# Two issuing queues and an uneven column cut for the last output tile of an adapter feed-forward kernel

## The chip, the cores and the metric

One Trainium2 chip, one core. The metric is the device time of one execution in microseconds. The time before is the median of three runs; a profile shows one more execution with every instruction's time.

## The reference

The input x has 8 x 128 = 1024 tokens of 512 numbers. Two layers are computed, each a dense product plus a gated low-rank part of 8 experts with 16 ranks each (128 columns together), and x is added at the end:

```
# layer 1 ("cond")
base1  = x @ W.T
logits = x @ Wr.T + 5 * one_hot(itok)           # 8 experts
gates  = softmax over the top 2, zero elsewhere
y      = base1 + 2 * ((x @ A1.T) * gates) @ B1.T
# layer 2 ("ffn")
base2  = y @ W_base.T + b_base
adapted = softmax(y @ W_gate.T) - sigmoid(y @ W_thr.T + b_thr) / 8
weights = max(adapted, 0) / sum
out    = x + base2 + 2 * ((y @ A2.T) * weights) @ B2.T
```

Everything is float32.

## The kernel before

The two layers are folded. F is the product of W and M2T (M2T holds layer 2's narrow matrices and its W_base) with the identity added in, so that x @ F gives x + base2 without its low-rank parts. Every float32 operand of a large product is split into a high and a low part of type float32r, and each product is made of three matmuls (high by high, high by low, low by high).

Tokens go in T = 8 tiles of P = 128, the contraction in K = 4 chunks of 128. In order of time PE computes F, then the narrow columns of x @ F for all tiles, G (the route of layer 1's adapter to the output), and then the output tiles. Output tile t lies in one bank of PSUM, 128 x 512: 12 matmuls of its x part (K x 3, `x_part`), later 6 matmuls of its low-rank parts (`lora`: 3 with hgT and G, 3 with hwT and B2T). VectorE adds the bias b_sb and writes the tile into out_sb, which lies in the memory of xT_sb, so the profile names it xT_sb. SyncE's queue stores each tile when out_set says that it is there.

The order at the end is written out by hand, engine by engine. PE: x parts of tiles 0 to 6, lora of tiles 0 to 3, then the x parts of the two column halves of the last tile (`out_x_half`, L521), lora of tiles 4 to 6, lora of the two halves (L565). The halves are HALF = 256 columns each and lie in banks 1 and 4 (HALF_BANK); bank 4 was tile 0's, so the second waits for tile 0's addition. VectorE: `out_sum` (L732) for tiles 0 to 6, then one addition for each half (L758). SyncE: a loop for tiles 0 to 5 (L229), tile 6 (L231), then for each half a wait on out_set and a store of 128 rows of 256 columns (L235), and at last a wait until all nine stores have landed. ScalarE issues no transfer; its last instruction is the high part of hwT for the second group of tiles (`hwT_high(1)`). GpSimd has no part in the end.

```python
            for h in range(2):
                half = slice(h * HALF, (h + 1) * HALF)
                sp.wait_ge(out_set, T + h)
                sp.dma_start(out_tiles[T - 1, :, half], out_sb[:, T - 1, half]).then_inc(stored, 16)

            sp.wait_ge(stored, 16 * (T + 1))
```

Of the kernel before, what the change touches and what calls it, by code (L numbers as in the profile page):

```python
# [33 lines left out]
P = 128  # L34
# [11 lines left out]
def adaln_ffn_kernel(nc, xT, itok, W, M1T, M2T, B1, B2T, b_base, b_thr, out):  # L46
    CHUNKS, _, K, CT = xT.shape
    _, Q, D = W.shape
    O = out.shape[1]
# [5 lines left out]
    T = CHUNKS * CT // P  # L55
# [5 lines left out]
    NX = N1 + N2  # L61
# [8 lines left out]
    out_tiles = out.rearrange("(t p) o -> t p o", p=P)  # L70
# [5 lines left out]
    with ctx:  # L76
# [13 lines left out]
        b_sb = sb("b_sb", [P, O])  # L90
# [51 lines left out]
        out_sb = xT_sb[:, :, :].rearrange("p k n -> p (k n)").rearrange("p (t o) -> p t o", o=O)  # L142
# [4 lines left out]
        G_BANK = [2, 3]  # L147
        Y2_BANK = [0, 1]
        OUT_BANK = [4, 5, 6, 7, 2, 3, 0]
        HALF = O // 2  # L150
        HALF_BANK = [1, OUT_BANK[0]]


        ld_m1, ld_b1, ld_b2, ld_b, ld_bthr, ld_itok = map(sem, (
# [5 lines left out]
        stored = sem("stored")  # L160
# [42 lines left out]
        @block.sync  # L203
        def _(sp):
            def load_m2_part(q, i):
                a, b = PART[i]
                sp.dma_start(M2T_sb[:, q, a:b], M2T_rows[q, :, a:b]).then_inc(ld_m2[q][i], 16)

            load_m2_part(0, 0)
            for h, (a, b) in enumerate(W_HALF):  # L210
                sp.dma_start(W_sb[:, 0, a:b], W_rows[0, :, a:b]).then_inc(ld_w_half[h], 16)
            load_m2_part(0, 1)
            for q in range(1, Q):
                sp.dma_start(W_sb[:, q, :], W_rows[q]).then_inc(ld_w[q - 1], 16)
                for i in range(2):
                    load_m2_part(q, i)
            sp.dma_start(xT_sb[:, :, chunk_tok(0)], xT[0]).then_inc(ld_x[0], 16)
            sp.dma_start(M1T_sb[:, :, :], M1T).then_inc(ld_m1, 16)
            for c in range(1, CHUNKS):
                sp.dma_start(xT_sb[:, :, chunk_tok(c)], xT[c]).then_inc(ld_x[c], 16)  # L220
            sp.dma_start(B1_sb[:, :, :], B1_rows).then_inc(ld_b1, 16)
            sp.dma_start(itok_sb[:, :], itok.broadcast_to([P, T])).then_inc(ld_itok, 16)
            sp.dma_start(bthr_sb[:, :], b_thr.broadcast_to([P, 1])).then_inc(ld_bthr, 16)
            sp.dma_start(B2T_sb[:, :], B2T).then_inc(ld_b2, 16)
            sp.dma_start(b_sb[:, :], b_base.broadcast_to([P, O])).then_inc(ld_b, 16)

            with sp.Fori(0, T - 2) as t:
                sp.wait_ge(out_set, t + 1)
                sp.dma_start(out_tiles[bass.ds(t, 1)], out_sb[:, bass.ds(t, 1), :]).then_inc(stored, 16)  # L229
            sp.wait_ge(out_set, T - 1)  # L230
            sp.dma_start(out_tiles[T - 2], out_sb[:, T - 2, :]).then_inc(stored, 16)  # L231
            for h in range(2):
                half = slice(h * HALF, (h + 1) * HALF)
                sp.wait_ge(out_set, T + h)
                sp.dma_start(out_tiles[T - 1, :, half], out_sb[:, T - 1, half]).then_inc(stored, 16)  # L235

            sp.wait_ge(stored, 16 * (T + 1))


        @block.gpsimd  # L240
# [41 lines left out]
        @block.scalar  # L282
        def _(act):
            nc.scalar.preload_act_table(ACT.Exp)

            def copy(dst, src):

                return nc.scalar.copy(dst, src)  # L288

            for q in range(Q):  # L290
                for i, (a, b) in enumerate(PART):
                    act.wait_ge(ld_m2[q][i], 16)
                    copy(M2T_hi[:, q, a:b], M2T_sb[:, q, a:b]).then_inc(m2_hi, 1)
            def x_high(c):
                act.wait_ge(ld_x[c], 16)
                copy(xT_hi[:, :, chunk_tok(c)], xT_sb[:, :, chunk_tok(c)]).then_inc(x_hi, 1)

            x_high(0)
            act.wait_ge(ld_m1, 16)
            copy(F_hi[:, :, 0:N1], M1T_sb[:, :, :]).then_inc(m1_hi, 1)  # L300
            x_high(1)

            def f_part(i, k):

                a, b = PART[i]
                act.wait_ge(f_mm, i * K + k + 1)
                copy(F_hi[:, k, N1 + a:N1 + b], bank[F_BANK[i][k]][:, 0:b - a]).then_inc(f_hi, 1)

            for k in range(K):
                f_part(0, k)  # L310
            x_high(2)

            def xn_copy(t):

                act.wait_ge(xn_mm, t + 1)
                copy(xn[:, t, :], bank[XN_BANK[t % 2]][:, 0:NX]).then_inc(xn_sc, 1)

            def hgT_high(g):

                act.wait_ge(hg_on_act, len(ON_ACT) * (g + 1))  # L320
                act.wait_ge(hg_on_pool, len(ON_POOL) * (g + 1))
                copy(hgT_hi[:, group_tok(g)], hgT[:, group_tok(g)]).then_inc(hg_hi, 1)

            def move_hg(g, blocks):

                act.wait_ge(hg_sq_set, g + 1)
                for a, b in blocks:
                    copy(square(hgT, g, a, b), turned_square(hg_sq, g, a, b)).then_inc(hg_on_act, 1)

            def move_hw(g, blocks):  # L330

                act.wait_ge(hw_sq_set, g + 1)
                for a, b in blocks:
                    copy(square(hwT, g, a, b), turned_square(hw_sq, g, a, b)).then_inc(hw_on_act, 1)

            def exp_gap(g):

                act.wait_ge(gap_set, g + 1)
                nc.scalar.activation(egap[:, g * GROUP:(g + 1) * GROUP], gap[:, g * GROUP:(g + 1) * GROUP],
                                     ACT.Exp).then_inc(exp1, 1)  # L340

            def exp_shifted(g):

                act.wait_ge(shift_set, 2 * (g + 1))
                nc.scalar.activation(ex[:, g * GROUP:(g + 1) * GROUP, :], shifted[:, g * GROUP:(g + 1) * GROUP, :],
                                     ACT.Exp).then_inc(exp2, 1)

            def hwT_high(g):

                act.wait_ge(hw_on_act, len(ON_ACT) * (g + 1))  # L350
                act.wait_ge(hw_on_pool, len(ON_POOL) * (g + 1))
                copy(hwT_hi[:, group_tok(g)], hwT[:, group_tok(g)]).then_inc(hw_hi, 1)

            for t in range(GROUP):
                f_part(1, t)
                xn_copy(t)
                if t == 1:
                    x_high(3)
            exp_gap(0)

            act.wait_ge(g_mm, 1)
            copy(G_narrow[:, :], bank[G_BANK[0]][:, 0:N2]).then_inc(gn_sc, 1)
            copy(G_hi[:, 0:CUT - N2], bank[G_BANK[0]][:, N2:CUT]).then_inc(g_hi, 1)
            act.wait_ge(g_mm, 2)
            copy(G_hi[:, CUT - N2:O], bank[G_BANK[1]][:, 0:N2 + O - CUT]).then_inc(g_hi, 1)
            xn_copy(GROUP)
            xn_copy(GROUP + 1)
            move_hg(0, ON_ACT[:QUARTERS])
            xn_copy(GROUP + 2)
            move_hg(0, ON_ACT[QUARTERS:2 * QUARTERS])  # L370
            xn_copy(GROUP + 3)
            move_hg(0, ON_ACT[2 * QUARTERS:])
            hgT_high(0)
            exp_gap(1)
            move_hg(1, ON_ACT[:2 * QUARTERS])
            exp_shifted(0)
            move_hg(1, ON_ACT[2 * QUARTERS:])
            hgT_high(1)
            move_hw(0, ON_ACT[:2 * QUARTERS])
            exp_shifted(1)  # L380
            move_hw(0, ON_ACT[2 * QUARTERS:])
            hwT_high(0)
            move_hw(1, ON_ACT)
            hwT_high(1)


        @block.tensor
        def _(pe):
# [110 lines left out]
            def x_part(dst, t, cols):  # L499
                terms = []  # L500
                for k in range(K):
                    terms += three(xT_hi[:, k, tok(t)], xT_lo[:, k, tok(t)], F_hi[:, k, cols], F_lo[:, k, cols])
                product(dst, terms, last=False)
# [11 lines left out]
            def out_x_half(h):  # L515

                if h == 0:
                    pe.wait_ge(y2_set, T // PAIR)
                else:
                    pe.wait_ge(out_set, 1)  # L520
                x_part(bank[HALF_BANK[h]][:, 0:HALF], T - 1, slice(NX + h * HALF, NX + (h + 1) * HALF))  # L521

            def lora(dst, t, cols):

# [37 lines left out]
            for t in range(GROUP, T - 1):  # L562
                out_lora(t)
            for h in range(2):
                lora(bank[HALF_BANK[h]][:, 0:HALF], T - 1, slice(h * HALF, (h + 1) * HALF))  # L565


        @block.vector
        def _(dve):
# [183 lines left out]
            for t in range(1, T - 1):  # L753
                out_sum(t)
            for h in range(2):
                half = slice(h * HALF, (h + 1) * HALF)
                dve.wait_ge(out_mm, T + h)
                nc.vector.tensor_tensor(out_sb[:, T - 1, half], bank[HALF_BANK[h]][:, 0:HALF], b_sb[:, half],  # L758
                                        ALU.add).then_inc(out_set, 1)


# [48 lines left out]
```

## Time and profile before

| what | value |
| --- | --- |
| median of three runs | 74.52 us (74.11 to 74.58) |
| the profiled execution's own time | 74.3 us |
| its span, first to last instruction | 72.5 us |
| PE (matmul) busy | 69.1 us, 95% |
| DVE (VectorE) busy | 44.8 us, 62% |
| ACT (ScalarE) busy | 33.6 us, 46% |
| POOL (GpSimd) busy | 10.6 us, 15% |
| written to the output | 2.10 MB |

The span is what the profile shows; some 1.8 us of the execution's time lie around it. PE and PEld are TensorE's matmuls and weight loads, which overlap; the ends of matmuls are modelled, so the distance between two starts tells their pace better than their duration. SPq is SyncE's own queue, where the instructions that issue transfers stand; they aren't counted as busy. L521 is line 521 of the kernel before.

### The profile page before, as it was taken

To read this page: it belongs to the slowest core of one execution; us is meant where nothing else is said; L and a number is where in the kernel's file an instruction comes from. 1 tells how busy PE (TensorE), PEld (TensorE's weight loads), DVE (VectorE), ACT (ScalarE), POOL (GpSimd) and SP (SyncE) were. 2 spreads that over 40 slices of the span, in tenths; PEclk is the share of its full clock that TensorE was granted. 3 is DMA by queue.
4 is the path that set the end of the run, shared out by engine and by line. 5 is a ranking of instruction groups with operands and counts; after the bars stand their busy time and mean duration, and the time that the engine had idled before them with its cause. 6 is when DMAs were issued, how large, how long until landed. Compare 5 with 4: busy or idle time off the path is not lost.

```text
span 72.5 us, 1211 instructions
## 1 busy us (share of the span) xinstructions
PE 69.1 (95%) x412; PEld 62.5 (86%) x412; DVE 44.8 (62%) x126; ACT 33.6 (46%) x89; POOL 10.6 (15%) x27
## 2 busy tenths in 40 slices
PE   5999999999999999999999999999999999999950
PEld 5589999999999999999868888888888888998840
DVE  2175998097910998894088995897793256303560
ACT  5322452668747610728991089649918950000000
POOL 2200000000399200006000060033008000000000
PEclk9999999999999999999999999999999999999999
DMA  0798999999500000000000000000000022720374
GB/s 3 230 294 236 359 338 368 381 350 312 193 6 0 0 0 0 0 14 0 0 5 0 0 0 0 0 0 0 0 0 0 9 111 92 270 106 0 146 270 163
DMA packets 6533, 7.71 MB, mean 106 GB/s; under 512 B 768, under 2 KB 4864, under 8 KB 6528
## 3 DMA queue, kind: packets, MB, share of 16 engines
q1 hardware_dynamic: 6528, 7.65, 31.8%
q8 instruction: 3, 0.05, 0.3%
q14 instruction: 2, 0.02, 0.1%
HBM read 5.55 MB, written 2.10 MB: 105 GB/s over the span
## 4 chain that ended last, share of the span: by engine, by line
PE 95%; DVE 1%; issue 0%
PE bank L392 67%; PE bank L407 21%; PE bank L495 3%; PE bank L414 2%; PE bank L402 2%; DVE xT_sb L758 1%
## 5 line engine op out<-in xcount | busy, mean ns | idle before, releaser
L392 PE MATMUL bank<-F_hi,xT_hi 128*128 128x274 f32 (+2 forms) x68 | 22.6, 332 | 0.0
L392 PE MATMUL bank<-F_lo,xT_hi 128*128 128x274 f32 (+2 forms) x68 | 22.4, 330 | 0.0
L392 PE MATMUL bank<-F_hi,xT_lo 128*128 128x274 f32 (+2 forms) x68 | 22.4, 329 | 0.0
L392 PEld LDWEIGHTS bank<-F_hi,xT_lo 128*128 128x128 f32 x68 | 12.8, 188 | 1.1
L392 PEld LDWEIGHTS bank<-F_hi,xT_hi 128*128 128x128 f32 x68 | 12.8, 188 | 1.0
L392 PEld LDWEIGHTS bank<-F_lo,xT_hi 128*128 128x128 f32 x68 | 12.8, 188 | 1.0
L732 DVE TENSOR_TENSOR xT_sb<-bank,b_sb 128x512 f32<-128x512 f32 x7 | 4.7, 689 | 8.0 <-PE bank L392 8.0
L407 PE MATMUL bank<-M2T_hi,W_lo 128*128 128x240 f32 (+1 forms) x32 | 9.3, 317 | 0.0
L288 ACT COPY hgT<-W_sb 32x128 f32<-32x128 f32 x24 | 7.1, 297 | 4.5 <-DVE W_sb L671 4.0
L288 ACT COPY M2T_sb<-W_sb 32x128 f32<-32x128 f32 x24 | 7.1, 297 | 3.8 <-DVE W_sb L671 3.2
L407 PE MATMUL bank<-M2T_lo,W_hi 128*128 128x240 f32 (+1 forms) x32 | 8.8, 320 | 0.0
L580 DVE TENSOR_TENSOR xT_lo<-xT_sb,xT_hi 128x1024 fp32r<-128x1024 f32 x4 | 5.3, 1337 | 5.5 <-ACT xT_hi L288 5.5
L407 PE MATMUL bank<-M2T_hi,W_hi 128*128 128x240 f32 (+1 forms) x32 | 6.6, 325 | 0.0
L288 ACT CAST M2T_hi<-M2T_sb 128x240 fp32r<-128x240 f32 (+1 forms) x8 | 3.7, 465 | 5.7 <-DMA M2T_sb<-in_M2T_dram 5.4
L407 PEld LDWEIGHTS bank<-M2T_lo,W_hi 128*128 128x128 f32 x32 | 6.1, 198 | 0.0
L407 PEld LDWEIGHTS bank<-M2T_hi,W_lo 128*128 128x128 f32 x32 | 6.1, 197 | 0.0
L407 PEld LDWEIGHTS bank<-M2T_hi,W_hi 128*128 128x128 f32 x32 | 5.2, 198 | 0.7 <-ACT M2T_hi L288 0.7
L288 ACT CAST xT_hi<-xT_sb 128x1024 fp32r<-128x1024 f32 x4 | 4.2, 1058 | 2.6 <-DMA xT_sb<-in_xT_dram 2.6
L392 PE MATMUL bank<-W_hi,hgT_hi 128*128 128x512 f32 (+1 forms) x18 | 5.1, 366 | 0.0
L392 PE MATMUL bank<-W_hi,hwT_hi 128*128 128x512 f32 (+1 forms) x18 | 5.1, 366 | 0.0
L288 ACT COPY xn<-bank 128x274 f32<-128x274 f32 x8 | 3.1, 391 | 3.8 <-PE bank L392 3.7
L269 POOL COPY hgT<-W_sb 32x128 f32<-32x128 f32 x8 | 2.3, 290 | 16.7 <-DVE W_sb L671 16.4
(89 smaller groups left out, 93.4 us busy)
## 6 DMA issues: line engine op xcount, KB each, us to landing
xT_sb<-in_xT_dram SPq DMA_DIRECT2D x4, 512.0 KB, 7.8
out_dram<-xT_sb SPq DMA_DIRECT2D x7, 256.0 KB, 2.0
M2T_sb<-in_M2T_dram SPq DMA_DIRECT2D x4, 205.0 KB, 4.3
W_sb<-in_W_dram SPq DMA_DIRECT2D x3, 256.0 KB, 4.4
M2T_sb<-in_M2T_dram SPq DMA_DIRECT2D x4, 120.0 KB, 4.0
M1T_sb<-in_M1T_dram SPq DMA_DIRECT2D x1, 272.0 KB, 6.5
W_sb<-in_W_dram SPq DMA_DIRECT2D x2, 128.0 KB, 2.3
B_sb<-in_B_dram SPq DMA_DIRECT2D x1, 256.0 KB, 8.8
```

What stands on the lines that cost most here:

```text
L269: nc.gpsimd.tensor_copy(square(hgT, g, a, b), turned_square(hg_sq, g, a, b)).then_inc(hg_on_pool, 1)
L288: return nc.scalar.copy(dst, src)
L392: mm = nc.tensor.matmul(dst, lhsT, rhs, start=first and n == 0, stop=last and n == len(terms) - 1)
L402: nc.tensor.matmul(bank[0][:, 0:P], ones, ones, start=True, stop=True)
L407: return nc.tensor.matmul(bank[F_BANK[i][k]][:, 0:b - a], W_part[:, q, k * P:(k + 1) * P], M2T_part[:, q, a:b], start=first, stop=last)
L414: return nc.tensor.matmul(bank[F_BANK[i][k]][:, 0:b - a], shifted_ident[:, WIDE:WIDE + P], shifted_ident[:, from_col:from_col + b - a], st ...
L495: last = nc.tensor.matmul(bank[Y2_BANK[j % 2]][:, i * N2:(i + 1) * N2], hgT[:, tok(PAIR * j + i)], G_narrow[:, :], start=True, stop=True)
L580: return nc.vector.tensor_tensor(lo, whole, hi.bitcast(F32), ALU.subtract)
L732: nc.vector.tensor_tensor(out_sb[:, t, :], bank[OUT_BANK[t]][:, :], b_sb[:, :], ALU.add).then_inc(out_set, 1)
L758: nc.vector.tensor_tensor(out_sb[:, T - 1, half], bank[HALF_BANK[h]][:, 0:HALF], b_sb[:, half], ALU.add).then_inc(out_set, 1)
```

## The change

The last tile's two column pieces are cut at column 288 (LAST_CUT): 288 and 224 columns, in place of 256 and 256. That holds for PE's x part and lora, for VectorE's addition and for the stores. Each piece's store is cut in two by rows: SyncE's queue stores partitions 0 to 63 and ScalarE's queue partitions 64 to 127, each after its own wait on out_set. There are eleven stores instead of nine, and the last wait counts them. Banks, the order of the matmuls and all else stay.

```diff
-        HALF = O // 2
+        LAST_CUT = [0, 288, O]
         HALF_BANK = [1, OUT_BANK[0]]
+
+        def half_of(h):
+            return bank[HALF_BANK[h]][:, 0:LAST_CUT[h + 1] - LAST_CUT[h]]
...
             for h in range(2):
-                half = slice(h * HALF, (h + 1) * HALF)
+                half = slice(LAST_CUT[h], LAST_CUT[h + 1])
                 sp.wait_ge(out_set, T + h)
-                sp.dma_start(out_tiles[T - 1, :, half], out_sb[:, T - 1, half]).then_inc(stored, 16)
-
-            sp.wait_ge(stored, 16 * (T + 1))
+                sp.dma_start(out_tiles[T - 1, 0:P // 2, half], out_sb[0:P // 2, T - 1, half]).then_inc(stored, 16)
+
+            sp.wait_ge(stored, 16 * (T + 3))
...
             hwT_high(1)
+            for h in range(2):
+                half = slice(LAST_CUT[h], LAST_CUT[h + 1])
+                act.wait_ge(out_set, T + h)
+                act.dma_start(out_tiles[T - 1, P // 2:P, half], out_sb[P // 2:P, T - 1, half]).then_inc(stored, 16)
...
-                x_part(bank[HALF_BANK[h]][:, 0:HALF], T - 1, slice(NX + h * HALF, NX + (h + 1) * HALF))
+                x_part(half_of(h), T - 1, slice(NX + LAST_CUT[h], NX + LAST_CUT[h + 1]))
...
-                lora(bank[HALF_BANK[h]][:, 0:HALF], T - 1, slice(h * HALF, (h + 1) * HALF))
+                lora(half_of(h), T - 1, slice(LAST_CUT[h], LAST_CUT[h + 1]))
...
-                half = slice(h * HALF, (h + 1) * HALF)
+                half = slice(LAST_CUT[h], LAST_CUT[h + 1])
                 dve.wait_ge(out_mm, T + h)
-                nc.vector.tensor_tensor(out_sb[:, T - 1, half], bank[HALF_BANK[h]][:, 0:HALF], b_sb[:, half],
+                nc.vector.tensor_tensor(out_sb[:, T - 1, half], half_of(h), b_sb[:, half],
                                         ALU.add).then_inc(out_set, 1)
```

## Rows read from the trace of the kernel before

**Rows 1.** The first page: span, busy time, granted clock, chain by engine

```profile
span 72.5 us, 1211 instructions
PE 69.1 (95%) x412; PEld 62.5 (86%) x412; DVE 44.8 (62%) x126; ACT 33.6 (46%) x89; POOL 10.6 (15%) x27
...
PEclk9999999999999999999999999999999999999999
...
PE 95%; DVE 1%; issue 0%
```

**Rows 2.** Chain of waits in order of time, its end: start, us, what

```profile
47.88 22.05 PE bank L392 x114
69.93 0.02 issue
69.96 0.42 DVE xT_sb L758
```

**Rows 3.** Timeline of the end: start us, duration us, engine, line, operation

```profile
68.92 0.28 PE L392 MATMUL bank<-W_hi,hwT_lo 128*128 128x256 f32 x1
...
69.24 0.42 DVE L758 TENSOR_TENSOR xT_sb<-bank,b_sb 128x256 f32<-128x256 f32 x1
69.25 0.36 SPq L231 DMA_DIRECT2D out_dram<-xT_sb  x1
...
69.64 0.28 PE L392 MATMUL bank<-W_hi,hwT_lo 128*128 128x256 f32 x1
69.69 0.39 SPq L235 DMA_DIRECT2D out_dram<-xT_sb  x1
69.96 0.42 DVE L758 TENSOR_TENSOR xT_sb<-bank,b_sb 128x256 f32<-128x256 f32 x1 [0.29 <-PE bank L392]
...
70.41 0.34 SPq L235 DMA_DIRECT2D out_dram<-xT_sb  x1
```

**Rows 4.** The DMA queue's own waits: total us, times, longest

```profile
SPq L76 <- DMA out_dram<-xT_sb: 1.4, 1, 1.4
```

**Rows 5.** Instructions of L235 and of the block's end, L76

```profile
L235 SPq DMA_DIRECT2D out_dram<-xT_sb x2: 340/363/386, 69.7 to 70.4; - x2
...
DMA to landing us min/median/max: 1.7/1.9/2.0
...
L76 SPq COMPARE_BRANCH  x1: 38/38/38, 72.1 to 72.1; - x1
...
L76 SPq EVENT_SEMAPHORE  x1: 17/17/17, 72.5 to 72.5; - x1
```

**Rows 6.** DMA view of 69 to 72.5 us, 40 slices of 0.0875 us

```profile
DMA  9999995100004899999999998569985000000000
GB/s 374 398 374 398 374 374 211 24 0 0 0 0 164 328 374 374 374 374 374 398 328 293 363 339 281 164 234 363 363 304 176 24 0 0 0 0 0 0 0 0
```

**Rows 7.** Timeline of PE: first and last start of runs of one width

```profile
12.92 0.27 PE L407 MATMUL bank<-M2T_lo,W_hi 128*128 128x240 f32 x1
...
13.70 0.28 PE L407 MATMUL bank<-M2T_hi,W_lo 128*128 128x240 f32 x1
...
28.57 0.29 PE L392 MATMUL bank<-F_hi,xT_hi 128*128 128x274 f32 x1
...
34.53 0.28 PE L392 MATMUL bank<-F_hi,xT_lo 128*128 128x274 f32 x1
34.65 0.39 PE L392 MATMUL bank<-F_hi,xT_hi 128*128 128x512 f32 x1
...
37.14 0.39 PE L392 MATMUL bank<-F_hi,xT_lo 128*128 128x512 f32 x1
...
61.35 0.28 PE L392 MATMUL bank<-F_hi,xT_hi 128*128 128x256 f32 x1
...
64.10 0.28 PE L392 MATMUL bank<-F_hi,xT_lo 128*128 128x256 f32 x1
```

**Rows 8.** Groups by line and form on VectorE, 57 to 72.5 us

```profile
L732 DVE TENSOR_TENSOR xT_sb<-bank,b_sb 128x512 f32<-128x512 f32 x7 | 4.7, 689 | 8.0 <-PE bank L392 8.0
L758 DVE TENSOR_TENSOR xT_sb<-bank,b_sb 128x256 f32<-128x256 f32 x2 | 0.8, 425 | 0.3 <-PE bank L392 0.3
```

**Rows 9.** Timeline of SyncE's queue: issues of loads

```profile
6.87 0.66 SPq L217 DMA_DIRECT2D xT_sb<-in_xT_dram  x1
...
12.65 1.58 SPq L222 DMA_DIRECT2D itok_sb<-in_itok_dram  x1
...
15.22 0.43 SPq L225 DMA_DIRECT2D b_sb<-in_b_base_dram  x1
```

**Rows 10.** Timeline of ScalarE, its last instruction

```profile
58.37 0.62 ACT L288 CAST hwT_hi<-M2T_sb 128x512 fp32r<-128x512 f32 x1
```

**Rows 11.** DMA view of 0 to 3 us, issues with median us to landing

```profile
M2T_sb<-in_M2T_dram SPq DMA_DIRECT2D x1, 120.0 KB, 2.1
```

## The prediction

> **What bounds the kernel now.** I read the first page, then the chain of waits, then the timeline of the last four microseconds, and last the DMA queue's own waits and transfers. The page shows one engine filled from the start to two and a half microseconds before the end: PE is busy for 69.1 us of a span of 72.5 us, and the chain that ended last is 95% PE [rows 1]. In order of time that chain is matmuls to 69.93 us and then one VectorE addition, 69.96 to 70.38 us [rows 2]. Nothing of the change touches the first 61 us, so what is to be priced is the last tile's PE work (L521 and L565) and the tail behind it.
>
> The tail, one step after the other [rows 3]: the last matmul starts at 69.64 and ends at 69.92; VectorE starts the second column piece at 69.96 and ends at 70.38; SyncE's queue issues that piece's store from 70.41 to 70.75. Then it waits 1.4 us for the transfer [rows 4], which lands 1.7 us after its issue began (the shorter of the two pieces' times, 1.7 and 2.0 us), at 72.1 us; the block's end takes the rest to 72.5 us [rows 5]. So from the last matmul to the end there are 72.5 - 69.92 = 2.6 us, of which 0.42 is arithmetic and 1.7 is one store of 128 KB. That is all that a change of the last stores and pieces can work on, and 1.3 of the 1.7 us passes after the issue has ended.
>
> The transfer itself, in slices of 0.0875 us [rows 6]: data of the stores issued at 69.25 (tile 6) and 69.69 (first piece) moves from about 70.05 us on, at about 374 GB/s, with a dip at the 26th slice (71.19 to 71.28 us, 164 GB/s); from there the last piece's data runs to about 71.73 us. The six slices behind the dip hold (234+363+363+304+176+24) x 0.0875 = 128 KB. So the last store's own movement is about 0.45 us; before it 0.86 us pass from the start of its issue to its first bytes, and behind it 0.37 us to the landing. The two fixed parts are nearly three quarters of the 1.7.
>
> **The change, part by part.**
>
> *TensorE's pieces, 256+256 to 288+224 columns.* 12 x-part and 6 lora matmuls for each piece, 36 in all, on the path. The pace is the distance between starts [rows 7]: 240 columns 0.78/7 = 0.111 us, 256 columns 2.75/23 = 0.120, 274 columns 5.96/47 = 0.127, 512 columns 2.49/11 = 0.226. From 274 to 512 a column adds 0.419 ns. 288 columns lie between measured rows: 0.127 + 14 x 0.00042 = 0.133. 224 columns are below the smallest one measured in this form. On the line it is 0.120 - 32 x 0.00042 = 0.106; from above, a floor by the weight loads could hold it at the pace of 240 (0.111) or, at worst, of 256 (0.120). Sums of 18 of each: before 36 x 0.120 = 4.31 us; after 4.30 on the line, 4.39 with 240's pace, 4.54 with 256's. I take the line, 0.00, because 240 columns still came faster than 256 by 0.008 for 16 columns, which shows no floor yet. Bounds 0 and +0.23 us. The granted clock is full all the way [rows 1] and the order of the matmuls is the same, so I see no reason for a change there.
>
> *VectorE's last piece.* 512 columns take 689 ns and 256 take 425 [rows 8], so a column costs 264/256 = 1.03 ns, and 224 columns take 392: -0.03 us on the path. The first piece grows to 458 ns and comes later: its matmuls end 6 x 0.013 = 0.08 after the 69.20 us of before, VectorE starts at 69.32 and is done at 69.78, still 0.18 us before it is wanted at 69.96. The larger first piece is hidden in that gap; past 0.18 us it would push the last piece by the excess.
>
> *The stores.* Two stores of 128 rows of 1 KB become four of 64 rows, two with rows of 1152 bytes and two of 896. SyncE's queue issues its half of the first piece at about 69.81 to 70.20 (0.39 us as in rows 3) and is free when the last piece is ready at 69.92 + 0.04 + 0.39 = 70.35, so the issue of the last piece is not queued behind it (0.15 us of slack). Its own issue: 0.34 us for 128 rows. With 64 rows nothing in the trace is the same; below, it could halve to 0.17; above, stay 0.34. Two rows tell how much of an issue depends on rows: the load of xT's first chunk has 4 rows for each of 128 partitions, 512 in all, and takes 0.66 us, that of the bias 128 rows and 0.43 [rows 9], so 384 rows make 0.23 us and 64 rows 0.04. I take -0.04.
>
> *The bytes.* 112 KB instead of 128 KB in the last piece, at the pace of the 0.45 us: -0.05 us. Bounds 0 (if time goes by rows, which stay 128) and -0.05; I take -0.03. The split into two halves does not cut this: the share of busy DMA engines is full in the slices before the dip and near full behind it [rows 6], so the 16 engines are what moves the bytes from one queue already. "Two transfers to disjoint partition halves: Don't bother", says the Trainium skill (DMA: Bandwidth & Descriptors, Rules for kernel authors), since both queues use the same 16 engines; by that rule the split gives only the sequencer's time, the 0.04 us above, and the sum does not move. The same page (How a descriptor splits into AXI transactions) has every transaction start at a 256-byte boundary: rows of 896 bytes that start at byte 1152 then cost as many beats of 32 bytes, 32, as rows of 1024 that start on a boundary; by that the -0.03 would be 0.
>
> *ScalarE's issues.* ScalarE's last instruction ends at 58.99 us [rows 10], so the added waits have nothing queued behind them but the block's end, which it used to reach eleven microseconds early. No row shows an issue by ScalarE. Nearest above nothing are SyncE's 0.34 to 0.39 us for these same tiles; far end 1.58 us, the issue of itok's load with a full queue ahead of it [rows 9]. I take SyncE's value, as the queue is empty: ScalarE issues at 69.81 and 70.38, beside SyncE. With 0.66 us (the longest issue without a stall, row xT) the second would begin at 69.81 + 0.66 = 70.47, end at 71.13, and land 1.7 - 0.34 = 1.36 later at 72.49: 0.4 us after the 72.1 of before. A first transfer on a queue that has not yet run can be late too; SyncE's own first one (120 KB, with nothing ahead) landed after 2.1 us [rows 11], but ScalarE's first one is the early piece, which has more than half a microsecond in hand over the last.
>
> The semaphore count, 16 x (T + 3) for six, one and four stores, is met by all eleven; the last wait is as long as the later of the two queues. The added instructions and the wider wait cost nothing before it.
>
> Sum: 0.00 (PE) - 0.03 (VectorE) - 0.04 (issue) - 0.03 (bytes) + 0 (ScalarE) = -0.10 us. Made against the profiled execution, whose span is 72.5 us with 1.8 us around it (74.3 us): 74.2 us. That execution lies 0.2 us under the median of the runs, 74.52 us, so the median goes to 74.4 us.
>
> **The rivals.**
>
> 1. *ScalarE's issue is longer than SyncE's.* Its second store is then the last to land. For it: this engine issues nothing in the trace, and its two issues stand in a row, so an extra x counts twice. Against: nothing else runs on it. At 0.66 us each the median becomes 74.5 + 0.4 = 74.9 us. It decides for slower by over 1% (0.75 us) from 69.81 + 2x + 1.36 = 72.85, x = 0.84 us; at 1.58 us the landing is 74.33 and the time 76.7 us. This is the case on the other side.
>
> 2. *The 224 columns don't run faster than 256.* Then 0.23 us goes onto PE's path, less the 0.10 of gains: 74.65 us. Against: the 240-column row. For: the weight load of 128 rows stays the same whatever the columns.
>
> 3. *The split does halve the fixed part of the issue.* -0.17 in place of -0.04, and with the full -0.05 by bytes: 74.3 us. Against: four times the rows (512 against 128) cost only half as much again [rows 9], so most of an issue is a fixed part.
>
> 4. *It changes nothing at all.* Rows set the pace of the transfer, the issue is fixed, and the two queues' packets interleave with a loss that eats VectorE's 0.03: 74.5 us.
>
> **How the numbers follow.** This kernel's measurement can tell about 1% (0.75 us) from no change. Forecast and cases next to it (-0.10, with rivals 3 and 4 at -0.25 and 0): 0.48 + 0.07 + 0.20. Rival 2: 0.05. Rival 1 up to 0.84 us an issue: 0.11; past it: 0.05. For something that the rows give no hint of, 0.02 is left on each side. All but that and the last part of rival 1 lies within 1%: same 0.48 + 0.07 + 0.20 + 0.05 + 0.11 = 0.91, slower 0.05 + 0.02 = 0.07, faster 0.02, because the whole removable part of the tail (0.03 + 0.17 + 0.05 = 0.25 us) is under 0.75. The range: the runs of before spread from 74.11 to 74.58 by themselves; down, 74.11 less 0.1 is 74.0; up, rival 1 at 0.66 us gives 74.9.
>
> **What would show it.** In the changed kernel's profile: distances of 0.133 and 0.106 us between matmul starts of 288 and 224 columns; the last matmul's end within 0.02 us of 69.92; VectorE's last piece near 392 ns and its first ending before the last may start; two issues at the same moment, about 70.38 us, on SyncE's and ScalarE's queues, each at 0.30 to 0.40 us; a last landing near 72.0 us; a span of 72.4 us. The forecast is wrong if ScalarE's issue is well over 0.4 us, if its transfer starts later than SyncE's beside it, or if the time around the span is no longer 1.8 us because a second queue is in use.

## The result, and the profile after

The changed kernel takes 75.12 us, median of 21 runs (74.45 to 75.85), against 74.52 us for the kernel before in as many (74.04 to 74.94). The ratio is 1.008, with a 95% interval of 1.006 to 1.010: slower by 0.6 us, and above the predicted range of 74.0 to 74.9 us. Some executions fall in a slower state of the chip, so ratios here and below compare fast ones alone, each with the kernel before on the same chip, and can differ a little from the quotient of two medians. The profiled execution took 75.5 us with a span of 73.7 us, so the time around the span is 1.8 us as before.

The page and the chain of waits of the changed kernel:

```profile
span 73.7 us, 1213 instructions
...
PE 68.9 (93%) x412; PEld 62.4 (85%) x412; DVE 45.6 (62%) x126; ACT 33.6 (46%) x89; POOL 10.7 (15%) x27
...
q1 hardware_dynamic: 6400, 7.51, 30.9%
q10 hardware_dynamic: 160, 0.13, 0.7%
...
PE 87%; DMA 5%; SPq 2%; ACT 1%; DVE 1%; issue 0%
```

A span 1.2 us longer is not the change's doing alone. In this execution the start of the chain goes through a load of M2T (DMA 5%) where that of before had PE work [rows 1], and the last matmul starts at 70.27 us instead of 69.64. Loads at the start vary from execution to execution. In a second profile of the same kernel, taken later, the last matmul starts at 69.52 us and the span is 72.9 us, with the same tail. So the measure used from here on is the tail: the end of the span less the start of the last matmul. It was 72.5 - 69.64 = 2.9 us before [rows 1, 3]; it is 73.7 - 70.27 = 3.4 us after, and 72.9 - 69.52 = 3.4 us in the second profile.

The timeline of the end, changed kernel:

```profile
69.85 0.36 SPq L235 DMA_DIRECT2D out_dram<-xT_sb  x1
69.92 0.46 DVE L766 TENSOR_TENSOR xT_sb<-bank,b_sb 128x288 f32<-128x288 f32 x1
...
70.27 0.27 PE L400 MATMUL bank<-W_hi,hwT_lo 128*128 128x224 f32 x1
70.41 0.55 SPq L239 DMA_DIRECT2D out_dram<-xT_sb  x1
70.41 0.58 ACTq L392 DMA_DIRECT2D out_dram<-xT_sb  x1
70.58 0.39 DVE L766 TENSOR_TENSOR xT_sb<-bank,b_sb 128x224 f32<-128x224 f32 x1 [0.20 <-PE bank L400]
...
71.00 0.59 SPq L239 DMA_DIRECT2D out_dram<-xT_sb  x1
```

VectorE does what was forecast: the first piece ends at 70.38, 0.2 us before the last may start, and the last takes 0.39 us instead of 0.42. But each issue is now 0.55 to 0.59 us long on SyncE's queue, where 128 rows took 0.34 to 0.39 [rows 3]. ScalarE's are longer still, and its stores land 2.3 us after their issues began, where the last store of before landed after 1.7 [rows 5]. Instructions of the two lines of stores and of the block's end (min/median/max in ns), and the longest-lasting wait of the store queue:

```profile
L239 SPq DMA_DIRECT2D out_dram<-xT_sb x2: 551/573/595, 70.4 to 71.0; - x2
...
L392 ACTq DMA_DIRECT2D out_dram<-xT_sb x2: 578/710/842, 70.4 to 71.0; - x2
...
DMA to landing us min/median/max: 2.3/2.3/2.3
...
L76 SPq COMPARE_BRANCH  x1: 38/38/38, 73.3 to 73.3; - x1
...
SPq L76 <- DMA out_dram<-xT_sb: 1.7, 1, 1.7
```

The last store of ScalarE begins its issue at 71.0 and lands at 73.3 us; nothing but that wait stands at the end. Where its 2.3 us go, the DMA queues show in the second profile of the changed kernel, where the last pair of issues begins at 70.25 and 70.28. Packets, MB and share of 16 engines in 71.5 to 71.85 us, then in 71.85 to 72.3 us (q1 is SyncE's queue, q10 ScalarE's):

```profile
q1 hardware_dynamic: 76, 0.06, 56.2%
q10 hardware_dynamic: 23, 0.01, 12.4%
...
q10 hardware_dynamic: 71, 0.05, 41.4%
q1 hardware_dynamic: 4, 0.00, 0.9%
```

and the DMA view of 69 to 73.5 us of that profile, slices of 0.1125 us:

```profile
GB/s 455 328 382 328 37 0 0 0 146 346 455 346 364 455 201 18 82 184 225 226 338 195 142 231 199 215 215 72 8 0 0 0 0 0 0 0 0 0 0 0
```

The last 112 KB are the six slices behind the dip of 142 GB/s and the end of the dip's own: from about 71.5 us, 1.25 us after SyncE's issue began (0.86 before [rows 6]), to about 72.15. Two shorter windows tell the halves apart, 71.6 to 71.79 us and 71.92 to 72.3 us:

```profile
q1 hardware_dynamic: 50, 0.04, 75.1%
q10 hardware_dynamic: 1, 0.00, 0.3%
...
q10 hardware_dynamic: 55, 0.04, 35.8%
```

SyncE's 56 KB move from about 71.5 to 71.9 us, and ScalarE's from about 71.8 to 72.2, although the two issues began 0.03 us apart. The halves are moved nearly one after the other, and each takes about 0.4 us for itself. Together they take 0.65 us for 112 KB, where 128 KB in one store took 0.45.

### The profile page after: what moved, and what is told of

Its sections match the earlier page's. It is cut to its first block, busy times and chain, and to the rows that moved or that the text cites. A ratio compares the mean times of both kernels' runs of the same rounds, so it can differ in the third digit from the quotient of the medians.

```text
span 73.7 us, 1213 instructions
## 1 busy us (share of the span) xinstructions
PE 68.9 (93%) x412; PEld 62.4 (85%) x412; DVE 45.6 (62%) x126; ACT 33.6 (46%) x89; POOL 10.7 (15%) x27
## 4 chain that ended last, share of the span: by engine, by line
PE 87%; DMA 5%; SPq 2%; ACT 1%; DVE 1%; issue 0%
PE bank L400 66%; PE bank L415 18%; DMA M2T_sb<-in_M2T_dram 5%; PE bank L503 3%; SPq L215 1%; ACT M2T_hi L292 1%; SPq L211 1%; DVE xT_sb L766 1%
## 5 line engine op out<-in xcount | busy, mean ns | idle before, releaser
L400 PE MATMUL bank<-F_hi,xT_hi 128*128 128x274 f32 (+3 forms) x68 | 22.6, 333 | 0.0
L400 PE MATMUL bank<-F_lo,xT_hi 128*128 128x274 f32 (+3 forms) x68 | 22.4, 330 | 0.0
L400 PE MATMUL bank<-F_hi,xT_lo 128*128 128x274 f32 (+3 forms) x68 | 22.4, 330 | 0.0
L588 DVE TENSOR_TENSOR xT_lo<-xT_sb,xT_hi 128x1024 fp32r<-128x1024 f32 x4 | 6.0, 1500 | 4.7 <-ACT xT_hi L292 4.7
L400 PE MATMUL bank<-W_hi,hwT_hi 128*128 128x512 f32 (+2 forms) x18 | 5.1, 366 | 0.0
L400 PE MATMUL bank<-W_hi,hgT_hi 128*128 128x512 f32 (+2 forms) x18 | 5.1, 366 | 0.0
L588 DVE TENSOR_TENSOR M2T_lo<-M2T_sb,M2T_hi 128x240 fp32r<-128x240 f32 (+1 forms) x8 | 4.0, 494 | 1.5 <-ACT M2T_hi L292 1.5
```

The costliest lines, as they stand in the source:

```text
L400: mm = nc.tensor.matmul(dst, lhsT, rhs, start=first and n == 0, stop=last and n == len(terms) - 1)
L588: return nc.vector.tensor_tensor(lo, whole, hi.bitcast(F32), ALU.subtract)
```

## The experiments

Four theories were on trial. **A**: two queues that issue at one moment slow each other. **B**: rows of 1152 and 896 bytes move slowly, as they don't begin and end on 256-byte boundaries. **C**: a store of part of the 128 rows is slow by itself, on whatever queue. **D**: ScalarE's queue is slower than SyncE's. C1 to C5 are finer forms of C, each explained in the expectation that uses it. The diffs are against the changed kernel. Where a run has fewer stores, its last wait counts fewer; those lines are left out.

| kernel | ratio to before (95%) | last matmul's start to end of span, us | issues of the last piece, us |
| --- | --- | --- | --- |
| before | 1 | 2.9 | 0.34 |
| changed, again | 1.010 (1.006 to 1.015) | 3.4 | 0.59, 0.84 |
| cut only | 1.000 (0.997 to 1.003) | 2.8 | 0.34 |
| split only | 1.007 (1.004 to 1.011) | 3.4 | 0.51, 0.75 |
| halves on one queue | 1.020 (1.016 to 1.024) | 4.4 | 0.59, 0.60 |
| 80 and 48 rows, one queue | 1.010 (1.006 to 1.014) | 3.5 | 0.42, 0.42 |
| split by columns | 1.003 (1.000 to 1.005) | 3.0 | 0.34, 0.37 |
| last piece on ScalarE | 1.000 (0.997 to 1.004) | 2.9 | 0.37 |
| only last piece split | 1.007 (1.003 to 1.011) | 3.4 | 0.55, 0.58 |
| every second row | 1.006 (1.002 to 1.010) | 3.3 | 0.51, 0.75 |
| 96 and 32 rows | 1.006 (1.002 to 1.009) | 3.2 | 0.34, 0.38 |
| 112 and 16 rows | 1.004 (1.001 to 1.008) | 3.2 | 0.34, 0.38 |
| cut at 384 | 1.012 (1.007 to 1.016) | 2.8 | 0.43 |

**The changed kernel again.**

> The changed kernel as it is, as the reference point on this chip. Both theories expect what was seen once: from the last matmul's end to the end of the span 3.1 us (2.6 before), the two issues at one moment 0.55 to 0.84 us each, a ratio to the kernel before of 1.006 to 1.010.

75.07 us against 74.45 for the kernel before on that chip; issues as in the first profile to a few ns (551 and 594, 578 and 841). The tail is a property of the kernel, not of one execution.

**The cut alone.**

```diff
-                sp.dma_start(out_tiles[T - 1, 0:P // 2, half], out_sb[0:P // 2, T - 1, half]).then_inc(stored, 16)
+                sp.dma_start(out_tiles[T - 1, :, half], out_sb[:, T - 1, half]).then_inc(stored, 16)
...
-                act.dma_start(out_tiles[T - 1, P // 2:P, half], out_sb[P // 2:P, T - 1, half]).then_inc(stored, 16)
```

> Only the cut at 288; the stores stay whole, 128 rows each, on SyncE's queue. Theory A (two queues issuing at one moment slow each other) expects all of the loss gone: issues of 0.34 to 0.39 us, landing 1.7 us or less after the last issue began, 2.5 us from the last matmul to the end, ratio 0.999. Theory B (rows of 1152 and 896 bytes that begin or end off a 256-byte boundary move slowly) expects about 200 GB/s in the last store, as in the changed kernel, so 112 KB in 0.55 us and more, and most of the loss kept: ratio 1.004 or more.

74.31 us against 74.45: no difference. B falls. The DMA view of 69 to 73.5 us, slices of 0.1125 us:

```profile
GB/s 309 364 437 364 364 328 55 0 0 0 127 346 437 364 364 419 327 356 379 348 204 297 382 279 32 0 0 0 0 0 0 0 0 0 0 0 0 0 0 0
```

The last store, 112 KB in rows of 896 bytes, is the last four slices above zero ((297+382+279+32) x 0.1125 = 111 KB), with up to 382 GB/s, about as fast as the aligned rows of before [rows 6]. Its tail is 0.1 us shorter than before, as theory A expected. It buys nothing, because PE spends that much more; see the next section.

**The two queues alone.**

```diff
-        LAST_CUT = [0, 288, O]
+        LAST_CUT = [0, 256, O]
```

> Only the two queues; the cut is back at 256 columns. Theory A expects the loss kept: issues of 0.55 us and more on both queues, landing 2.0 and 2.3 us, 3.1 us from the last matmul to the end, ratio 1.007. Theory B expects issues as long as in the changed kernel at most, but data at 330 GB/s or more and the loss gone to at least a half: 2.8 us or less, ratio 1.003 or less.

The loss is kept: 74.98 us against 74.45, ratio 1.007, tail 3.4 us. The interval, 1.004 to 1.011, overlaps that of the changed kernel (1.006 to 1.015), so all of the loss that can be resolved is the split's.

**Both halves on SyncE's queue.**

```diff
-        LAST_CUT = [0, 288, O]
+        LAST_CUT = [0, 256, O]
...
                 sp.dma_start(out_tiles[T - 1, 0:P // 2, half], out_sb[0:P // 2, T - 1, half]).then_inc(stored, 16)
+                sp.dma_start(out_tiles[T - 1, P // 2:P, half], out_sb[P // 2:P, T - 1, half]).then_inc(stored, 16)
...
-                act.dma_start(out_tiles[T - 1, P // 2:P, half], out_sb[P // 2:P, T - 1, half]).then_inc(stored, 16)
```

> Cut at 256, each piece's store halved by rows as in the change, but both halves on SyncE's queue. Theory A expects two issues one after the other of some 0.3 us each with nothing beside them: last landing later than before by one issue, 0.3 us, ratio 1.004. Theory C (stores of 64 rows are slow by themselves, whatever queue they stand on) expects data at 200 GB/s here too and issues of 0.5 us or more each: last landing later by 0.6 us or more, ratio 1.008 or more.

Timeline of SyncE's queue and VectorE's last piece:

```profile
69.35 0.55 SPq L239 DMA_DIRECT2D out_dram<-xT_sb  x1
69.61 0.42 DVE L763 TENSOR_TENSOR xT_sb<-bank,b_sb 128x256 f32<-128x256 f32 x1 [0.29 <-PE bank L397]
69.94 0.61 SPq L240 DMA_DIRECT2D out_dram<-xT_sb  x1
70.59 0.59 SPq L239 DMA_DIRECT2D out_dram<-xT_sb  x1
71.23 0.60 SPq L240 DMA_DIRECT2D out_dram<-xT_sb  x1
```

With nothing issued beside it, a store of 64 rows still takes 0.55 to 0.61 us to issue; the one of tile 6 with 128 rows of twice the width, just ahead on the same queue, took 0.36. So A doesn't explain the long issues. Four of them in a row push the last one to 71.23, though the piece was there at 70.03: tail 4.4 us, ratio 1.020. The DMA view of 69 to 73.5 us, slices of 0.1125 us:

```profile
GB/s 364 346 73 0 0 0 127 291 473 364 346 419 273 64 200 200 137 18 0 73 182 237 82 9 0 100 237 191 55 0 36 164 200 146 37 0 0 0 0 0
```

The last five slices above zero are the last store: (36+164+200+146+37) x 0.1125 = 66 thousand bytes, its 64 rows, in about 0.45 us, with nothing else in flight. The whole store of before, twice the bytes, took as long [rows 6]. So half the rows don't move in half the time, even alone on SyncE's queue.

**Halves by columns.** 128 rows of 128 columns on each queue, the cut at 256.

```diff
-                sp.dma_start(out_tiles[T - 1, 0:P // 2, half], out_sb[0:P // 2, T - 1, half]).then_inc(stored, 16)
+                mid = LAST_CUT[h] + 128
+                sp.dma_start(out_tiles[T - 1, :, LAST_CUT[h]:mid], out_sb[:, T - 1, LAST_CUT[h]:mid]).then_inc(stored, 16)
...
-                act.dma_start(out_tiles[T - 1, P // 2:P, half], out_sb[P // 2:P, T - 1, half]).then_inc(stored, 16)
+                mid = LAST_CUT[h] + 128
+                act.dma_start(out_tiles[T - 1, :, mid:LAST_CUT[h + 1]], out_sb[:, T - 1, mid:LAST_CUT[h + 1]]).then_inc(stored, 16)
```

> Cut at 256; each piece's store is halved over the two queues as in the change, but by columns: 128 rows of 128 columns (512 bytes) each, issued at one moment. Theory A (issues at one moment slow each other) expects 0.55 us and more for each issue again, ratio 1.006 or more. Theory C (what is slow is a store of 64 partitions, not the second queue) expects 0.34 to 0.40 us for each on SyncE's queue and no more than 0.5 on ScalarE's, landing at most 1.8 us after the issue began, ratio 0.999 to 1.002.

Instructions of the two lines, and the issues of the DMA view of 69 to 73.5 us with their median us to landing:

```profile
L240 SPq DMA_DIRECT2D out_dram<-xT_sb x2: 340/364/387, 69.6 to 70.3; - x2
L394 ACTq DMA_DIRECT2D out_dram<-xT_sb x2: 373/382/392, 69.6 to 70.3; - x2
...
out_dram<-xT_sb SPq DMA_DIRECT2D x2, 64.0 KB, 1.8
out_dram<-xT_sb ACTq DMA_DIRECT2D x2, 64.0 KB, 2.0
```

Two queues issue at one moment in 0.34 to 0.39 us each: A falls for the issues, C stands. The ratio is 1.003, its interval of 1.000 to 1.005 reaches C's forecast. The figures to landing are medians of two stores. Of each queue it is the last one that counts: SyncE's lands after 1.7 us, as before [rows 5], and ScalarE's, issued at the same moment, after 1.9. Even so split, the transfer isn't faster than one store.

**The last piece on ScalarE's queue, whole.** The cut at 256.

```diff
-            for h in range(2):
...
-                sp.wait_ge(out_set, T + h)
-                sp.dma_start(out_tiles[T - 1, 0:P // 2, half], out_sb[0:P // 2, T - 1, half]).then_inc(stored, 16)
...
+            sp.wait_ge(out_set, T)
+            sp.dma_start(out_tiles[T - 1, :, half], out_sb[:, T - 1, half]).then_inc(stored, 16)
...
-                act.dma_start(out_tiles[T - 1, P // 2:P, half], out_sb[P // 2:P, T - 1, half]).then_inc(stored, 16)
+            act.wait_ge(out_set, T + 1)
+            act.dma_start(out_tiles[T - 1, :, half], out_sb[:, T - 1, half]).then_inc(stored, 16)
```

(SyncE stores columns 0 to 255, ScalarE 256 to 511.)

> Cut at 256, both pieces whole with 128 rows; the first is issued by SyncE, the last by ScalarE alone. This prices ScalarE's issue without anything beside it. Theory A expects it as long as SyncE's, 0.34 to 0.39 us, and a landing after 1.7 us: ratio 1.000. Theory D (ScalarE's queue is slower by itself) expects 0.5 us or more, ratio 1.002 or more. Theory C alone says nothing against 0.34.

```profile
70.90 0.37 ACTq L390 DMA_DIRECT2D out_dram<-xT_sb  x1
```

0.37 us, landing after 1.8, tail 2.9 us, ratio 1.000. An issue of the last piece costs 0.03 us more on ScalarE's queue than on SyncE's (0.34), and the tail is as long as before; D falls.

**Only the last piece split.** The cut at 256; SyncE stores the first piece whole.

```diff
-                sp.dma_start(out_tiles[T - 1, 0:P // 2, half], out_sb[0:P // 2, T - 1, half]).then_inc(stored, 16)
+                if h == 0:
+                    sp.dma_start(out_tiles[T - 1, :, half], out_sb[:, T - 1, half]).then_inc(stored, 16)
+                else:
+                    sp.dma_start(out_tiles[T - 1, 0:P // 2, half], out_sb[0:P // 2, T - 1, half]).then_inc(stored, 16)
```

(ScalarE issues its half of the last piece only.)

> Cut at 256; the first piece is stored whole by SyncE's queue, only the last is halved by rows over two queues. ScalarE's issue of 64 rows has no issue of its own ahead of it. Theory C expects 0.55 to 0.6 us on both queues and a landing 2.0 us after the issue began, 0.3 us later than before: ratio 1.003 to 1.005. Theory A expects the 0.84 us of the changed kernel's second pair for ScalarE and a landing after 2.3 us: ratio 1.007.

The issues take 0.55 and 0.58 us, as C expected. ScalarE's, without one of its own ahead, is 0.58 and not the 0.84 of theory A; yet its store landed 2.3 us after the issue began, behind SyncE's 2.0, as A expected. The ratio is 1.007; its interval, 1.003 to 1.011, holds both forecasts. So ScalarE's landing is late even where its issue is hardly longer than SyncE's.

**Every second row.** Even partitions by SyncE, odd ones by ScalarE; the cut at 256.

```diff
-                sp.dma_start(out_tiles[T - 1, 0:P // 2, half], out_sb[0:P // 2, T - 1, half]).then_inc(stored, 16)
+                sp.dma_start(out_tiles[T - 1, 0:P:2, half], out_sb[0:P:2, T - 1, half]).then_inc(stored, 16)
...
-                act.dma_start(out_tiles[T - 1, P // 2:P, half], out_sb[P // 2:P, T - 1, half]).then_inc(stored, 16)
+                act.dma_start(out_tiles[T - 1, 1:P:2, half], out_sb[1:P:2, T - 1, half]).then_inc(stored, 16)
```

> Cut at 256, two queues, 64 rows for each store as in the change, but SyncE stores the even partitions and ScalarE the odd ones, so each store reaches over all 128 partitions. If the count of 64 rows makes a store long to issue (theory C1), the issues take 0.55 to 0.6 us again and the ratio is 1.007. If it is that the rows come from one half of the partitions (theory C2), the issues take 0.34 to 0.4 us, the data moves at 300 GB/s or more, and the ratio is 1.001 or less.

0.51 to 0.55 us on SyncE's queue and 0.59 and 0.75 on ScalarE's, ratio 1.006. Which of the partitions are stored doesn't matter for the issue; that they are 64 and not 128 does.

**96 and 32 rows, 112 and 16 rows.** The same two queues, the cut at 256, the rows cut at 96 or at 112:

```diff
-                sp.dma_start(out_tiles[T - 1, 0:P // 2, half], out_sb[0:P // 2, T - 1, half]).then_inc(stored, 16)
+                sp.dma_start(out_tiles[T - 1, 0:96, half], out_sb[0:96, T - 1, half]).then_inc(stored, 16)
...
-                act.dma_start(out_tiles[T - 1, P // 2:P, half], out_sb[P // 2:P, T - 1, half]).then_inc(stored, 16)
+                act.dma_start(out_tiles[T - 1, 96:P, half], out_sb[96:P, T - 1, half]).then_inc(stored, 16)
```

> Cut at 256, two queues, SyncE stores partitions 0 to 95 and ScalarE 96 to 127. Theory C1 in the form that fewer rows cost more (0.34 us for 128, 0.57 for 64) expects some 0.45 us for 96 rows and 0.6 us or more for 32. If any store that is not of all 128 rows falls out of a fast path (theory C3), both take 0.5 us or more, with 32 rows not much longer than 96 or even shorter, since there is less to issue. Ratio 1.004 to 1.01 by both.

> As the run with 96 and 32 rows, with 112 and 16. Theory C3 expects an issue of 112 rows as long as one of 96 or longer, and one of 16 rows as the shortest of all partial ones, since the work above a fixed part follows the rows: with 64 rows at 0.57 and some fixed 0.3, 16 rows 0.37 and 112 rows 0.77. Theory C1 expects 112 rows near 0.38 and 16 rows the longest, 0.7 us or more.

Neither theory held. C1 was right about 112 rows and C3 about 16, each wrong about the other store, and both were wrong about 96 and 32. The issues for 96 and 32 rows, then for 112 and 16:

```profile
L239 SPq DMA_DIRECT2D out_dram<-xT_sb x2: 336/360/384, 70.2 to 71.0; - x2
L392 ACTq DMA_DIRECT2D out_dram<-xT_sb x2: 380/392/404, 70.2 to 71.0; - x2
```

```profile
L239 SPq DMA_DIRECT2D out_dram<-xT_sb x2: 335/360/385, 69.4 to 70.1; - x2
L392 ACTq DMA_DIRECT2D out_dram<-xT_sb x2: 379/392/404, 69.4 to 70.1; - x2
...
out_dram<-xT_sb ACTq DMA_DIRECT2D x2, 16.0 KB, 2.2
...
L76 SPq COMPARE_BRANCH  x1: 38/38/38, 72.2 to 72.2; - x1
```

16, 32, 96, 112 and 128 rows are all issued in 0.34 to 0.40 us (128 rows in 0.43 where the issue stands right behind another one, in the run with the cut at 384); 64 rows take 0.51 to 0.61. The issue neither grows nor shrinks with the rows. But the tail is still 3.2 us with short issues, and the ratios are 1.006 and 1.004: most of the added tail, 0.4 of 0.5 us, is not in the length of the issues.

The figure of 2.2 us for ScalarE's 16 KB must not be taken at its word. All stores count one semaphore, and the profile gives each 16 counts to the next store in the order of the issues. With 112 and 16 rows, the DMA view of 71.66 to 72 us has packets of SyncE's queue alone, and the last landing comes at 72.2:

```profile
q1 hardware_dynamic: 13, 0.01, 8.3%
```

So it is SyncE's store of 112 rows that lands last, 2.1 us after its issue began at 70.13, where 128 rows alone took 1.7; ScalarE's 16 rows had moved by 71.66. With 96 and 32 rows the packets behind 72.49 us are again all SyncE's. Partial stores on one queue (the next run) land after 1.7 to 1.9 us, which points to two queues with stores in flight together; 96 or 112 rows on a queue by themselves were not tried. The DMA view of 69 to 73.5 us for 96 and 32 rows, slices of 0.1125 us:

```profile
GB/s 0 0 0 91 309 382 419 364 382 328 55 0 0 0 127 346 437 346 346 437 301 201 228 246 292 255 173 237 310 237 119 27 0 0 0 0 0 0 0 0
```

Behind the data of tile 6 (346 to 437 GB/s) the split pieces move at 173 to 310 GB/s, and the last slices are thin (119 and 27).

**80 and 48 rows on one queue.**

```diff
-                sp.dma_start(out_tiles[T - 1, 0:P // 2, half], out_sb[0:P // 2, T - 1, half]).then_inc(stored, 16)
+                sp.dma_start(out_tiles[T - 1, 0:80, half], out_sb[0:80, T - 1, half]).then_inc(stored, 16)
+                sp.dma_start(out_tiles[T - 1, 80:P, half], out_sb[80:P, T - 1, half]).then_inc(stored, 16)
```

(and none on ScalarE's queue; cut at 256.)

> As the run with both halves on SyncE's queue (ratio 1.020, issues of 0.55 to 0.61 us), but with 80 and 48 rows in place of 64 and 64. If stores of 64 rows alone are long to issue, as 16, 32, 96 and 112 rows were not (theory C4), these four issues take 0.33 to 0.40 us each, the last one begins 0.4 us after the piece is ready and not 0.85, and the ratio is 1.004 to 1.007. If SyncE's queue is slow with any pair of partial stores back to back (theory C5), the issues take 0.5 us or more and the ratio stays at 1.015 or above.

```profile
69.51 0.38 SPq L239 DMA_DIRECT2D out_dram<-xT_sb  x1
69.77 0.42 DVE L763 TENSOR_TENSOR xT_sb<-bank,b_sb 128x256 f32<-128x256 f32 x1 [0.29 <-PE bank L397]
69.93 0.43 SPq L240 DMA_DIRECT2D out_dram<-xT_sb  x1
70.41 0.42 SPq L239 DMA_DIRECT2D out_dram<-xT_sb  x1
70.87 0.42 SPq L240 DMA_DIRECT2D out_dram<-xT_sb  x1
```

The issues take 0.38 to 0.43 us, nearer to C4 than to C5 (the three of 0.42 and 0.43 stand right behind another issue, as the 128 rows of the next run do, with 0.43), and the tail is 0.86 us less than with two times 64 rows on the same queue (3.5 against 4.4). The ratio, 1.010, is between the two forecasts: the last issue comes 0.7 us after the piece was ready at 70.19, as the first piece's two issues are still in the way.

**A cut at 384.** Whole stores on SyncE's queue, as in the run with the cut alone.

```diff
-        LAST_CUT = [0, 288, O]
+        LAST_CUT = [0, 384, O]
```

> Only the cut, moved to 384 + 128 columns, all whole stores on SyncE's queue. If the pace of matmuls goes on falling on the line of columns, 128 columns take 0.066 us each, the last piece is ready before VectorE has done the first (0.56 us), and VectorE's 0.29 us for the last begins late: the end from the last matmul is then about as before less 0.13 (VectorE) less 0.2 (bytes) plus some 0.15 of waiting, 2.4 us. If there is a floor near 0.11 us per matmul, PE's path grows by 18 x 0.045 = 0.8 us and the ratio is 1.007 or more.

The tail shrinks by 0.1 us, to 2.8, and yet the ratio is 1.012. Starts of the x part's matmuls for the last piece, 128 columns, and the last issue:

```profile
63.28 0.27 PE L396 MATMUL bank<-F_lo,xT_hi 128*128 128x128 f32 x1
...
64.40 0.28 PE L396 MATMUL bank<-F_hi,xT_lo 128*128 128x128 f32 x1
...
70.92 0.43 SPq L239 DMA_DIRECT2D out_dram<-xT_sb  x1
```

1.12/10 = 0.112 us a matmul, for half the columns of before, which took 0.120 [rows 7]. There is a floor at 0.11 us where the line of columns gives 0.120 - 128 x 0.00042 = 0.066, and 18 x 0.046 = 0.8 us of PE work come on top, as the second case of its expectation said. A weight load stands before each of these matmuls; the Trainium skill (TensorE: Matmul & The Clock Gate, LDWEIGHTS) has a load last its column count over 1.2 ns, 107 ns for 128. The measured pace of 0.112 is near that. The profile draws each load as 0.19 us long, overlapping the next, so that the loads are the floor is likely and not shown.

No kernel of the study is faster than the one before. With the cut alone or the last store on ScalarE's queue the time is the same.

## Why the prediction was wrong

**The step that failed** is the pricing of the row split: -0.04 us for SyncE's issue and 0 for ScalarE's queue beside it, with a last landing near 72.0 us. Measured in the second profile of the changed kernel, the last landing comes 2.3 us after the issue began instead of 1.7. The next two paragraphs are its two parts; the second is the larger.

**The issues.** The prediction took -0.04 us for an issue of 64 rows and 0.34 to 0.39 for ScalarE's, and bounded SyncE's from above by 0.34: fewer rows could only be cheaper. They measured 0.55 to 0.59 on SyncE's and 0.58 and 0.84 on ScalarE's queue. The rows that it used, 128 and 512 rows [rows 9], were loads and lie above 64, and no row lay below; a line through two points was taken for a bound. Splitting by columns (0.34 to 0.39) and the whole last piece on ScalarE (0.37) show that the long issue comes neither from the second queue nor from ScalarE, and the runs with 16, 32, 48, 80, 96 and 112 rows that among the counts tried it is 64 alone. Why ScalarE's second issue of 64 rows is longer still, 0.84, no run shows.

**The bytes and the second queue.** Forecast: -0.03 us for the bytes, the split changing nothing. Measured in the second profile of the changed kernel: first bytes 1.25 us after the issue began instead of 0.86 (0.25 of these 0.39 are the longer issue of SyncE), and 0.65 us of movement instead of 0.45. Together 0.59, which is the 2.3 - 1.7 = 0.6 us of the later landing. The movement is longer because ScalarE's half begins some 0.3 us behind SyncE's and takes 0.4 us by itself; a half alone on SyncE's queue took 0.45, as long as the whole. The prediction's reason for a zero, that the same 16 engines move the bytes from either queue, bounded the gain and not the loss. With 96 or 112 rows on SyncE's queue the issues are short and 0.4 us of added tail stays, there with SyncE's own store landing last. Why ScalarE's half begins late, and why two stores of unequal size end late, stays open. The Trainium skill (DMA: Bandwidth & Descriptors, Rules for kernel authors), cited in the prediction, advises against splitting a transfer into partition halves. The runs agree and add the price: not nothing but 0.5 us here, and the sequencer's time was not saved but grew. Of the rule on 256-byte boundaries in the Trainium skill (DMA: Bandwidth & Descriptors, How a descriptor splits into AXI transactions) nothing can be seen at this size: with the cut alone the tail is 0.1 us shorter, as the sum by bytes said.

**PE.** Forecast 0.00 us with bounds 0 and +0.23; with the pace of 240 columns it would have been 0.09 above the line's 4.30. From the first x-part matmul of the last tile to the last matmul it was 69.64 - 61.35 = 8.29 us before [rows 3, 7]. In the second profile of the changed kernel it is 69.52 - 61.15 = 8.37, in the cut alone 69.75 - 61.37 = 8.38, in the split alone 69.33 - 61.04 = 8.29. So the cut costs 0.09 us on PE's path, and that eats the 0.1 us that it wins in the tail. The x part's matmuls of 224 columns in the cut alone:

```profile
62.95 0.26 PE L396 MATMUL bank<-F_hi,xT_hi 128*128 128x224 f32 x1
...
64.17 0.27 PE L396 MATMUL bank<-F_hi,xT_lo 128*128 128x224 f32 x1
```

Twelve of them, 1.22/11 = 0.111 us apart: the pace of 240, the middle of the three values named. The argument that 240 came faster than 256 showed only that the floor wasn't above 0.111.

**VectorE.** As forecast: 392 ns for 224 columns and 456 for 288 (forecast 458), the first piece hidden in its gap of 0.2 us, now measured.

**The rivals.** Rival 1 had the right place (ScalarE's issue is the longer one and its store lands last) and nearly the right size at its near end: 0.66 us an issue and a time of 74.9, against a mean of 0.71 and 75.12. Its mechanism was wrong, so the near hit is luck: a whole store is not slow on ScalarE's queue, and the two issues don't add, since the first ends (70.99 us) before the last piece is stored from (71.0). Rival 2's condition did not come true, as 224 columns ran faster than 256 (0.111 against 0.120 us), but not down to the line's 0.106, which cost 0.09 us of its 0.23. Rivals 3 and 4 did not happen. As a sum: 0.09 (PE) - 0.03 (VectorE) + 0.6 (from the start of the last issue to the landing) = +0.66 us, against a measured 0.60. That the change stayed within 1%, to which the prediction gave 0.91, owes nothing to its sum: all that it counted as gain but VectorE's 0.03 was missing, and the losses came from terms held at or below nothing.

## What to carry to other kernels

The last store of a kernel is mostly latency (0.86 us before its first byte and 0.37 behind its last, of 1.7): halving it over two queues halves neither, half the rows took as long to move as all of them, and the pair lands when the later one does. When a price is bounded "from above" by the nearest row, ask whether the row bounds it or only lies nearby; a shape that the trace has never shown (64 rows) can lie outside. When several queues count one semaphore, ask the packets of each queue, and not the landings, which store was last. And cutting a tail by giving the last piece fewer columns pays only as long as its matmuls still shrink with them: here to about 240 columns.

## What the runs showed of the hardware

- A store of 64 partitions, contiguous or every second one, from rows of 896 to 1152 bytes, takes 0.51 to 0.61 us to issue on SyncE's queue; 96, 112 and 128 partitions take 0.34 to 0.39, 80 and 48 take 0.38 to 0.43, 16 and 32 (on ScalarE's queue) 0.38 to 0.40. An issue right behind another one is 0.05 to 0.1 us longer: 128 partitions then took 0.43, 64 took 0.59 to 0.61. Why 64 is singular stays open.
- ScalarE's second issue of 64 rows in a row beside SyncE's takes 0.75 to 0.84 us, its first 0.58 to 0.59. Also open; with 16, 32 and 128 rows it doesn't happen.
- 64 rows of 1 KB alone on SyncE's queue move in about 0.45 us, as long as 128 rows.
- With stores of equal size issued on both queues at one moment, ScalarE's lands later, by 0.2 us where both have 128 rows of 512 bytes and by 0.3 us with 64 rows each (2.3 against 2.0 in the run with only the last piece split). With 112 rows on SyncE's queue and 16 on ScalarE's it is SyncE's that ends last, 2.1 us after its issue began. Why was not settled.
- Matmuls of float32r with 128 moving columns start 0.112 us apart, like those with 240 and 224 columns (0.111): a floor.
